# Half-array scores in a cross-attention, and a new order of work in the stages around it

**Trace summary.** The page is one execution under the profiler, slowest core; times in us unless marked ns, Lnnn a source line. Parts: engine busy times, 40 slices in busy tenths (PEclk is TensorE's granted clock), DMA queues, the critical chain, the costliest instruction groups (busy, mean ns, idle before and its releaser), DMA issues. The chain is left out here.

```text
span 686.1 us, 9045 instructions
## 1 busy us (share of the span) xinstructions
PE 591.5 (86%) x3213; PEld 341.8 (50%) x3213; DVE 469.4 (68%) x1020; ACT 326.8 (48%) x515; POOL 95.5 (14%) x96
## 2 busy tenths in 40 slices
PE   3998799989688998799998478998989989897775
PEld 3443477866444555446666223554535445354434
DVE  2476465765748885544445789889898998982865
ACT  2334345533345554132221365776767767653640
POOL 1001222110164440100000200101101011000100
PEclk9999799999969999799999589999999999998657
DMA  8100000000030000410100600000000000000000
GB/s 312 12 0 0 1 1 2 1 1 1 1 93 1 1 2 2 155 28 20 31 15 1 181 0 0 1 1 1 0 1 0 1 0 1 0 0 1 1 0 32
DMA packets 11000, 15.50 MB, mean 23 GB/s; under 512 B 2768, under 2 KB 7760, under 8 KB 10704
## 3 DMA queue, kind: packets, MB, share of 16 engines
q1 hardware_dynamic: 10960, 14.97, 7.0%
HBM read 14.44 MB, written 0.52 MB: 22 GB/s over the span
## 5 line engine op out<-in xcount | busy, mean ns | idle before, releaser
L1592 PE MATMUL psum<-l_xnT,l_wqkv 128*128 128x512 f32 x96 | 51.6, 649 | 14.5 <-ACT l_q L1483 6.2
L1406 DVE TENSOR_TENSOR l_r<-l_r,l_t 128x1024 f32<-128x1024 f32 x48 | 57.2, 1220 | 0.1
L1406 DVE TENSOR_TENSOR l_t<-l_q 128x1024 f32<-128x1024 f32 (+1 forms) x32 | 55.5, 1753 | 0.4 <-ACT l_q L1483 0.4
L1313 POOL TENSOR_TENSOR rstd<-rstd,nhalf 128x4 f32<-128x4 f32 x16 | 24.5, 1532 | 213.1 <-DVE rstd L1350 213.1
L1078 ACT ACTIVATE m_sg<-psum 128x512 f32<-128x512 f32 x32 | 19.0, 597 | 59.4 <-PE psum L1176 59.4
L1483 ACT ACTIVATE l_q<-psum,l_cols 128x512 f32<-128x512 f32 x48 | 32.8, 683 | 26.0 <-PE psum L1592 26.0
L1112 DVE TENSOR_TENSOR m_fT<-m_sg,psum 128x512 f32<-128x512 f32 x32 | 21.9, 688 | 32.8 <-ACT m_sg L1078 32.8
L1175 PE MATMUL psum<-xT,m_wg 128*128 128x512 f32 x64 | 34.7, 625 | 1.5 <-DVE m_fT L1112 1.5
L1592 PEld LDWEIGHTS psum<-l_xnT,l_wqkv 128*128 128x128 f32 x96 | 17.5, 202 | 36.5 <-issue 22.9
L862 DVE TENSOR_REDUCE x_max<-psum 128x4 f32<-128x512 f32 x32 | 21.9, 686 | 18.0 <-PE psum L969 18.0
L1184 PEld LDWEIGHTS psum<-m_wd,m_fT 128*128 128x128 f32 x256 | 30.8, 192 | 6.7 <-issue 6.7
(11 more groups left out here) (263 smaller groups left out, 1273.9 us busy)
## 6 DMA issues: line engine op xcount, KB each, us to landing
l_wqkv<-in_lwqkv_dram SPq DMA_DIRECT2D x4, 384.0 KB, 5.1
m_wg<-in_mwg_dram SPq DMA_DIRECT2D x8, 128.0 KB, 2.3
m_wu<-in_mwu_dram SPq DMA_DIRECT2D x8, 128.0 KB, 2.5
m_wd<-in_mwd_dram SPq DMA_DIRECT2D x1, 1024.0 KB, 6.9
l_wf<-in_lwf_dram SPq DMA_DIRECT2D x4, 256.0 KB, 5.4
l_wm<-in_lwm_dram SPq DMA_DIRECT2D x1, 1024.0 KB, 8.2
xres<-in_x_dram SPq DMA_DIRECT2D x1, 512.0 KB, 3.6
p_wkT<-in_pwkT_dram SPq DMA_DIRECT2D x1, 512.0 KB, 4.1
```

Of the source, the lines that this page charges most:

```text
L1313: pool.tensor_tensor(S.rstd[:, h], S.rstd[:, h], S.nhalf[:, 0:HB], ALU.pow).then_inc(N.rstd, 1)
L1406: dve.tensor_tensor(out, x, y, op).then_inc(ham, 1)
L1592: pe.matmul(psum[:, Q_BANK[n]], wqkv[:, l, ORDER[n]], xnT[:, h], start=True, stop=True).then_inc(q_in, 1)
```

**Starting point.**

- time, median of 3: 688.21 us (687.16 to 689.73)
- profiled execution: 687.9 us
- its span: 686.1 us
- TensorE busy: 591.5 us (86%)
- VectorE busy: 469.4 us (68%)
- ScalarE busy: 326.8 us (48%)
- GpSimd busy: 95.5 us (14%)

**Task.**

```python
x = x + performer(ln(x))        # ends in: out1 + elu(out1 @ W1 + b1) @ W2 + b2, then a layer norm
# second: 16 heads of 8 channels
qh, kh, vh = heads(q @ Wq.T + bq), heads(k @ Wk.T + bk), heads(v @ Wv.T + bv)
attn = softmax(einsum('bhqd,bhkd->bhqk', qh, kh) * 8 ** -0.5, axis=-1)
x = x + einsum('bhqk,bhkd->bhqd', attn, vh) @ Wo.T + bo
x = x + experts(ln(x))
# fourth: four layers
for i in range(4):
    x = x + attention(ln1(x))   # q, k, v as quaternions (x, diff, roll, cos(x)), two Hamilton
                                # products, a spectral filter, a projection
    x = x + gelu(ln2(x) @ fc_w + fc_b) @ mproj_w + mproj_b
x = x + masked_cross_attention(ln(x))
x = x + routed_experts(ln(x))
```

**Change tried.** In the Performer's end the order of the second half's hidden blocks against the first half's changes on three engines. In the cross-attention the key copy also negates and scales the keys, the scores use 64 partitions of both operands, and the groups are taken in the order 0, 2, 1, 3, so that neighbours lie in different halves. VectorE shifts every other group only; for the others ScalarE shifts inside the exponential, one instruction a head. The masked keys are half as large. In the layers some products, copies and Hamilton steps stand at other places, and one of two filler products is left out.

```diff
 # the Performer's end: VectorE
             ffn_dve.scale(dve, 1, 1, xhat[:, half(1)])
+            ffn_dve.negative(dve, 0, 2)
             ffn_dve.shift(dve, 1, 1)
-            for f in range(2, PFB):
-                ffn_dve.negative(dve, 0, f)
-            for f in range(2, PFB):
-                ffn_dve.gather(dve, 0, f)
+            ffn_dve.negative(dve, 0, 3)
+            ffn_dve.gather(dve, 0, 2)
+            ffn_dve.negative(dve, 1, 0)
+            ffn_dve.gather(dve, 0, 3)
...
 # TensorE
-            ffn_pe.bias(pe, 0)
-            ffn_pe.stream(pe, 0)
-            ffn_pe.down(pe, 0, 0, 2)
             ffn_pe.bias(pe, 1)
             ffn_pe.turn(pe, 1, 0)
             ffn_pe.stream(pe, 1)
...
+                ffn_pe.hidden(pe, 1, f, BANK[1][f])
+            ffn_pe.bias(pe, 0)
+            ffn_pe.stream(pe, 0)
+            ffn_pe.down(pe, 0, 0, 2)
...
 # the cross-attention: VectorE
-                    dve.tensor_reduce(mx[:, j, k * XHC:(k + 1) * XHC], s, AX.X, ALU.max).then_inc(mxr, 1)
...
+                    dve.tensor_reduce(mn[:, j, h], s, AX.X, ALU.min).then_inc(mnr, 1)
+                    if i % 2 == 0:
+                        dve.wait_ge(mnr, n * XC + (i + 1))
+                        dve.tensor_tensor(e[:, j, h], mn[:, j, h, None].broadcast_to([P, XHC, P]), s, ALU.subtract).then_inc(sub, 1)
...
 # ScalarE
+                    if i % 2 == 0:
...
+                        m = act.activation(ap, ap, ACT.Exp)
+                    else:
+                        act.wait_ge(mnr, n * XC + (i + 1))
+                        for r in range(XHC):
+                            h = k * XHC + r
+                            m = act.activation(e[:, j, h], psum[:, k, r * P:(r + 1) * P], ACT.Exp, bias=mn[:, j, h:h + 1], scale=-1.0)
...
 # TensorE
+                    if n:
+                        pe.wait_ge(sub, (n - 1) * XC // 2 + first // 2 + 1)
+                        pe.wait_ge(ex, (n - 1) * XC + first + XB)
+                    for k in GROUPS[first:first + XB]:
+                        rows_, c_ = slice(k // XB * XR, k // XB * XR + XR), k % XB * XHC
+                        pe.matmul(psum[:, k], qT[rows_, n * P:(n + 1) * P], km[rows_, j, c_:c_ + XHC].rearrange("p h n -> p (h n)"),
+                                  start=True, stop=True).then_inc(s_in, 1)
...
 # the layers
-WARM = 2
+WARM = 1
...
 # VectorE
+                        dve.wait_ge(dif, u * 3 + 3)
+                        hamilton(u, 12, 15)
                         dve.wait_ge(q_out, u * NQ + NQ)
-                        dve.wait_ge(dif, u * 3 + 3)
-                        hamilton(u, 12, 16)
+                        hamilton(u, 15, 16)
...
 # ScalarE
+                    if o is not None:
+                        take_norm(o, second_norm(o), LW2, LB2)
+                    if u is not None:
                         take_q(u, 4)
                     if o is not None:
-                        take_norm(o, second_norm(o), LW2, LB2)
                         switch(ACT.Gelu)
                         gelu(o)
                     if u is not None:
-                        take_q(u, 5)
...
                         cosine(u, 2)
+                        take_q(u, 5)
...
 # TensorE
-                        project(u, 2, 4)
-                        reduce(u, 1)
-                        project(u, 4, NQ)
+                        project(u, 2, 3)
                     if o is not None:
                         bias(o, 1, 7)
+                    if u is not None:
+                        project(u, 3, 4)
+                        reduce(u, 1)
+                        project(u, 4, 5)
...
                         reduce(u, 2)
+                        project(u, 5, NQ)
```

More of the change, by code:

```diff
@@ L456, in slot @@
         def slot(n, j):
+            if n == LATE - 1:
+                dve.wait_ge(xo, HB + XO0)
+                ffn_dve.statistics(dve, 0, 0, xhat[:, 0:HB])
             shift_q(n + 1, 1 - j)
@@ L459, in slot @@
             if n == LATE - 1:
-                dve.wait_ge(xo, HB + XO0)
-                ffn_dve.statistics(dve, 0, 0, xhat[:, 0:HB])
-            if n == LATE:
                 ffn_dve.scale(dve, 0, 0, xhat[:, 0:HB])
@@ L681, in finish @@
             ffn_dve.scale(dve, 1, 1, xhat[:, half(1)])
+            ffn_dve.negative(dve, 0, 2)
             ffn_dve.shift(dve, 1, 1)
-            for f in range(2, PFB):
-                ffn_dve.negative(dve, 0, f)
-            for f in range(2, PFB):
-                ffn_dve.gather(dve, 0, f)
+            ffn_dve.negative(dve, 0, 3)
+            ffn_dve.gather(dve, 0, 2)
+            ffn_dve.negative(dve, 1, 0)
+            ffn_dve.gather(dve, 0, 3)
+            ffn_dve.negative(dve, 1, 1)
+            ffn_dve.gather(dve, 1, 0)
+            ffn_dve.negative(dve, 1, 2)
+            ffn_dve.gather(dve, 1, 1)
+            ffn_dve.negative(dve, 1, 3)
             dve.wait_ge(y_in, 1)
             ffn_dve.statistics(dve, 2, 0, y0)
[L689 to L693, removed]
+            ffn_dve.gather(dve, 1, 2)
+            ffn_dve.gather(dve, 1, 3)
             ffn_dve.scale(dve, 2, 0, y0)
@@ L747, in finish @@
             pe.wait_ge(L["in_row"], 80)
+            ffn_pe.bias(pe, 1)
+            ffn_pe.turn(pe, 1, 0)
+            ffn_pe.stream(pe, 1)
+            for f in range(2):
+                if f:
+                    pe.wait_ge(hmr, f + 2)
+                ffn_pe.hidden(pe, 1, f, BANK[1][f])
             ffn_pe.bias(pe, 0)
@@ L750, in finish @@
             ffn_pe.down(pe, 0, 0, 2)
[L751 to L757, removed]
+            pe.wait_ge(hmr, 4)
+            ffn_pe.hidden(pe, 1, 2, BANK[1][2])
+            ffn_pe.hidden(pe, 1, 3, BANK[1][3])
             ffn_pe.down(pe, 0, 2, PFB)
-            ffn_pe.hidden(pe, 1, 3, BANK[1][3])
             ffn_pe.down(pe, 1, 0, PFB)
@@ L781, in finish @@
                 ffn_act.positive(act, 0, f)
+            ffn_act.exp(act, 0, 2)
             act.wait_ge(S.in_x0, 16 * 10)
+            act.activation(S.x0nbk[:], S.x0cols[:, 1:2], ACT.Copy, scale=NEG).then_inc(S.nbk_made, 1)
+            act.wait_ge(S.nbk_made, 1)
             for h in range(2):
                 act.wait_ge(S.k_psum, h + 1)
-                act.activation(S.x0kT[:, h * HALF:(h + 1) * HALF], psum[:, 4 + h], ACT.Identity, bias=S.x0cols[:, 1:2]
+                act.activation(S.x0kT[:, h * HALF:(h + 1) * HALF], psum[:, 4 + h], ACT.Identity, bias=S.x0nbk[:], scale=NEG
                                ).then_inc(S.kT_made, 1)
             ffn_act.turned(act, 1, 0)
[L788 to L791, removed]
+            ffn_act.exp(act, 0, 3)
+            for f in range(PFB):
                 ffn_act.positive(act, 1, f)
-                ffn_act.exp(act, 1, f - 1)
+                if f:
+                    ffn_act.exp(act, 1, f - 1)
             ffn_act.exp(act, 1, PFB - 1)
@@ L800 @@
 XH, XD = 16, 8
+NEG = -float(XD) ** -0.5
 XC = 4
@@ L805 @@
 DIVIDE, OUTPUT, RESIDUAL = 1, 3, 3
+XB, XR = 2, 64
+XHB = XH // XB
+GROUPS = (0, 2, 1, 3)
 def stage_cross0(nc, S, A):
@@ L818, in stage_cross0 @@
         wide1 = sb("x_wide_ones", [P, XHC * XWIDE])
-        km = sb("x_km", [P, 2, XH, P])
-        mx = sb("x_max", [P, 2, XH])
+        km = sb("x_km", [P, 2, XHB, P])
+        mn = sb("x_min", [P, 2, XH])
         e, eT = sb("x_e", [P, 2, XH, P]), sb("x_eT", [P, 2, XH, P])
@@ L825, in stage_cross0 @@
             "x_zero", "x_ones", "x_v_psum", "x_v", "x_q_psum", "x_qT", "x_x_bo"))
-        kmr, s_in, mxr, sub, ex, t_in, t_out, o_in, rd, o_out, y_in, y_out = (sem(n) for n in (
-            "xl_km", "xl_s_psum", "xl_max", "xl_e_sub", "xl_e", "xl_eT_psum", "xl_eT", "xl_o_psum", "xl_rden",
+        kmr, s_in, mnr, sub, ex, t_in, t_out, o_in, rd, o_out, y_in, y_out = (sem(n) for n in (
+            "xl_km", "xl_s_psum", "xl_min", "xl_e_sub", "xl_e", "xl_eT_psum", "xl_eT", "xl_o_psum", "xl_rden",
             "xl_attT", "xl_y_psum", "xl_x"))
-        S0, E0, T0, Y0 = 2 * XC, XC, 2, 2
+        S0, T0, Y0 = 2 * XC, 2, 2
         with nc.Block() as block:
@@ L850, in _ @@
                     pool.wait_ge(s_in, n * XC + XC)
-                    pool.tensor_tensor(km[:, n % 2], kT[:, None, n * P:(n + 1) * P].broadcast_to([P, XH, P]),
-                                       S.headmask[:, :, None].broadcast_to([P, XH, P]), ALU.mult).then_inc(kmr, 1)
+                    pool.tensor_tensor(km[:, n % 2], kT[:, None, n * P:(n + 1) * P].broadcast_to([P, XHB, P]),
+                                       S.headmask[:, :, None].broadcast_to([P, XHB, P]), ALU.mult).then_inc(kmr, 1)
             @block.vector
@@ L857, in _, with shift @@
                 dve.wait_ge(S.in_x0, 16 * 10)
-                def shift(n, j, k):
-                    s = psum[:, k].rearrange("p (h n) -> p h n", h=XHC)
-                    dve.wait_ge(s_in, n * XC + (k + 1 + S0))
-                    dve.tensor_reduce(mx[:, j, k * XHC:(k + 1) * XHC], s, AX.X, ALU.max).then_inc(mxr, 1)
[L863 to L866, removed]
+                def shift(n, j, i):
+                    k = GROUPS[i]
```

(42 more changed lines are left out.)

**Forecast.** The prediction took TensorE to set the pace in the cross-attention, with VectorE and ScalarE waiting on each other at the Performer's end and VectorE on down products in the layers: 688.2 - 12 - 2 - 4 = 670 us, range 660 to 682.

**Effect.** The edit saved 4.0% of the run time.

The changed kernel takes 661.31 us (661.1 to 661.95), against 688.85 us for the kernel before in the same comparison: ratio 0.9602, interval 0.9585 to 0.962. Its profiled execution took 661.13 us, its span is 659.4 us. That is 27.5 us less, where 18 were forecast.

The account below looks back on a forecast made before the run.

Parts of the forecast that it names:

- all three named causes: Half arrays in the cross-attention, interleaved hidden blocks at the Performer's end, and the sixth projection moved in the layers.
- 12 us for the cross-attention: Cross-attention: half-array score products and fewer VectorE subtractions bring a block to 6.5 us, 12 us gained.
- 2 for the Performer's end: Performer's end: interleaving the second half's hidden blocks earlier returns 2 to 3 us of waits; 2 entered the sum.
- 4 for the layers: Layers: moving the sixth projection behind the down products starts them earlier, cutting VectorE's 14.5 us wait; 4 us counted.
- The half arrays decide most of it: Cross-attention: score products side by side in two array halves were to decide most of the whole gain.
- now ends near the next round's start: Layers: the moved copy of the sixth projection ends late in the round, so only 4 us were counted.
- 1.1 was assumed: Cross-attention, ScalarE: a group of four short exponentials costs between 0.63 and 2.5 us, taken as 1.1.
- TensorE loses about 2.1 us a block: Cross-attention: if half-array pairs overlap, TensorE's 4.2 us of score products a block falls by about 2.1 us.
- 8.0 to 6.5 was assumed: Cross-attention: a block falls from 8.0 to 6.5 us, with VectorE and ScalarE near 5.9 us plus waits.
- 8 x 1.5: Cross-attention: eight batch blocks, each 1.5 us shorter, make the 12 us gained.

**Why the prediction held, and where its sizes were off.**

The kernel was forecast at 670 us, with 660 to 682 as the range; it took 661.31, near the low end. The direction and all three named causes were right. The three sizes were not: 12 us for the cross-attention, 2 for the Performer's end and 4 for the layers, against 8.0, 4.8 and 11.1 measured, and 3.0 more came from a stage that nothing in the code touched. The 4.0 us too much in one term covered part of the 9.9 too few in the other two, so that the sum came out nearer than its terms were; that part is luck. "The half arrays decide most of it" did not hold: they carry 8.0 of the 26.7 us between the profiled spans.

**The layers are the main cause, and were sized at a third.** 11.1 of the 26.7 us come from them, 10.5 of these from six rounds that became 1.75 us shorter each. (A round is one half of the batch in one layer. In five profiled kernels with these layers every round is 27.17 us, and the stage is 244.8 to 247.0 us; the rest of the spread lies in its first and last stretches.) What did it: two products of TensorE, the sixth projection and the bias, 0.86 and 1.05 us to the next instruction's start, stood between the second norm and its transposes, and the feed-forward behind them delayed the down products that VectorE waited for. With just these two put back, a round went from 27.17 to 28.99 us (28.92 before), the layers from 244.8 to 257.4 us and the kernel to 674.03 us. With the filler (a product whose result nobody reads) and the old order of the Hamilton steps put back instead, VectorE's wait stayed at 0.6 us a round, the round grew by 0.25 us only, and the layers took 249.0 us. The new order of ScalarE's copies was not put back by itself, so its share is not known. The prediction named the moved projection and VectorE's wait of 14.5 us for the down products, but put it at seven rounds, where the row counts six waits, and held that ScalarE's copy of that projection, which moved along, "now ends near the next round's start", so it counted 4 us. It took nothing back: the wait fell by 1.8 us a round and the round by 1.75. The bias product, which moved as well, was not counted. The timeline of the changed kernel shows the transposes (L1603) right behind the norm:

```profile
460.69 1.12 DVE L1380 TENSOR_SCALAR xhat<-l_x,mv,rstd 128x128 f32<-128x128 f32 x4 [0.37 <-POOL rstd L1338]
461.07 1.02 PE L1620 MATMUL psum<-l_xnT,l_wqkv 128*128 128x512 f32 x2
461.93 0.60 PE L1603 MATMUL psum<-ident,xhat 128*128 128x128 f32 x4
...
470.83 0.89 DVE L1368 BATCH_NORM_STATS2 stats<-psum 128x6 f32<-128x128 f32 x4 [0.62 <-PE psum L1669]
```

From the norm's last block (461.81) to the transposes is 0.1 us, where it had been 1.9.

**The half arrays do run side by side, and are nearly all of the cross-attention's gain.** A pair is two score products that TensorE is given one behind the other. With the two products of a pair in the same half, nothing else changed (the masked keys stayed half as large), the stage took 85.8 us against 78.4, and 86.3 before the change. With all subtractions back on VectorE and the half arrays kept, it took 79.1. So moving subtractions from VectorE into ScalarE's exponentials is worth 0.7 us. Its price on ScalarE was sized well: a group of four short exponentials took 1.16 us, where 1.1 was assumed.

**The gain per block was oversized.** "TensorE loses about 2.1 us a block" halved its busy time of 4.2 us. Busy time counts the tail of each pass beside the next engine work; the time until the next instruction starts is what a product costs. A full product cost 0.86 us before (started at 240.03, the next work at 240.89), so a pair 1.72. An overlapping pair costs 1.06 (222.07 to 223.13 below). Two pairs save about 1.3 us, not 2.1. The Trainium skill, on the page TensorEngine Tiling (Array Packing), section Overview, Theoretical Speedup, gives up to 2 times for a contraction of at most 64; the trace gives 1.72 / 1.06 = 1.6 against the full array, and 1.91 / 1.06 = 1.8 against the same halves in turn.

**On top came a loop, and blocks that do not count.** A block, one of the stage's eight batches, went from 8.24 to 6.97 us, where 8.0 to 6.5 was assumed. Around the block the waits close a loop, seen in the changed kernel's timeline:

```profile
221.48 0.66 PE L1001 MATMUL psum<-ident,x_e 128*128 128x128 f32 x4
...
222.07 1.13 PE L993 MATMUL psum<-x_km,x_qT 64*128 64x512 f32 x4
...
223.13 0.49 PE L1022 MATMUL psum<-x0w,x_attT 128*128 128x128 f32 x2
223.23 0.69 DVE L874 TENSOR_REDUCE x_min<-psum 128x4 f32<-128x512 f32 x1 [0.32 <-PE psum L993]
...
223.95 0.69 DVE L877 TENSOR_TENSOR x_e<-x_min,psum 128x512 f32<-128x512 f32 x1
...
224.68 0.63 ACT L934 ACTIVATE x_e<-x_e 128x512 f32<-128x512 f32 x1 [1.81 <-DVE x_e L877]
...
225.21 0.58 ACT L945 ACTIVATE x_eT<-psum 128x512 f32<-128x512 f32 x1
...
225.84 0.43 PE L1014 MATMUL psum<-x_eT,x_v 128*32 128x128 f32 x8 [0.30 <-ACT x_eT L945]
```

Scores, minimum (the scores are negated now), subtraction, exponential, the fourth copy and the next values follow each other with no slack. With ScalarE's fourth copy moved ahead of its third exponential the block fell to 6.61 us and TensorE was busy in 14.00 of 14 us. So TensorE still sets nearly all of the pace, and the loop costs 0.36 us. Finally, "8 x 1.5" counted eight blocks. Only five intervals are full ones (5 x 1.27 = 6.4 us); up to the first division the stage gained 2.0 us (30.53 to 28.51) and behind the last full block it lost 0.4 us (14.57 to 15.00).

**The Performer's end was undersized.** With the old order back, that stage took 191.3 us, against 186.1 with the new one (185.5 to 187.7 over the runs that share its code), and the waits of 5.1 and 4.6 us between VectorE and ScalarE were back. The forecast took 2 us of them into its sum; 4.8 came back. The same code of this stage spread over 2.2 us in those runs, so the 4.8 is known to about 1 us.

**3.0 us are not shown to belong to the change.** The experts' stage, not touched, fell from 99.44 to 96.48 us. Its length went with TensorE's granted clock in its second 8 us, counted from the first statistics. The eight profiled kernels, with the same code in this stage:

| kernel | clock in the second 8 us | stage, us |
|---|---|---|
| changed kernel | 1.00 | 96.48 |
| fourth copy moved | 1.00 | 96.48 |
| the two products put back | 1.00 | 96.48 |
| all shifts on VectorE | 1.00 | 96.47 |
| Performer's old order | 0.79 | 97.76 |
| pairs in the same half | 0.79 | 97.78 |
| kernel before | 0.59 | 99.44 |
| filler and Hamilton order put back | 0.57 | 99.45 |

The last differs from the changed kernel only in the layers, which come later. So the 3 us follow from where the clock fell, and no line of the change is shown to set that. The four timed runs of the changed kernel lie within 0.9 us, so it seems to meet the shorter length each time; only one of them was profiled. Without the 3 us the change is worth some 24 us.

**What to carry to other kernels.**

A wait at the consumer is bought back at the instruction that stands, in program order, between a ready operand and its first use: look on the producing engine for work that could as well run later, and count all of it. Price a product by the start of the next instruction, not by its busy time, before halving it, and add what each switch between the full and the half array costs; and count only the full rounds of a pipeline. Date the stages of every run by a common instruction before a total is credited to a change: here stages with the same code moved by 3 us.

**What was not expected of the hardware.**

Going from the full array to a half and back cost time at both ends of a pair, and nothing inside it. With both products of a pair in one half, the pair held TensorE 1.91 us, against 1.72 for two full products at the same granted clock of 1.00. Of its four passes, the first started at 223.79 and the others as follows (each line from a window of its own):

```profile
224.32 0.59 PE L993 MATMUL psum<-x_km,x_qT 64*128 64x512 f32 x1
...
224.75 0.59 PE L993 MATMUL psum<-x_km,x_qT 64*128 64x512 f32 x1
...
225.18 0.59 PE L993 MATMUL psum<-x_km,x_qT 64*128 64x512 f32 x1
```

The two middle steps are 0.43 us, as long as a pass on the full array (240.03 to 240.46 to 240.89 in the kernel before). Only the first step, 0.53, and the one from the last pass to the next full-array work, 0.52 (to 225.70), are longer. In the overlapping pair of the changed kernel two passes start within 0.01 us of each other, and the next two 0.53 us later:

```profile
222.07 0.70 PE L993 MATMUL psum<-x_km,x_qT 64*128 64x512 f32 x2
...
222.60 0.59 PE L993 MATMUL psum<-x_km,x_qT 64*128 64x512 f32 x2
```

Its 1.06 us are thus two steps of 0.43 and the same 0.2 us at the ends: the passes themselves ran two at a time, and the ends are what leaves 1.6 of a factor of 2. Ahead of a pair, the last transpose also held TensorE 0.20 us instead of 0.11. A full product ahead of the narrower value products (128*32) likewise took 0.95 us, not 0.86 (241.33 to 242.28 in the kernel before). Why the ends cost this was not separated.

TensorE's clock at a stage's start differs between runs of the same code there. In the changed kernel the first 8 us of the experts were granted 0.79 on average and the second 1.00; with the filler and Hamilton order put back, 1.00 and then 0.57, where 0.50 would be the lower level, 1.2 GHz, throughout (columns: length, PE busy, clock, DMA share, GB/s):

```profile
265.52:273.52 8.00, 5.38 (x26) 1.00 0.71 225
273.52:281.52 8.00, 8.00 (x16) 0.57 0.26 107
```

Ahead of it TensorE had been busy 5.38 of 8 us at full clock. In the changed kernel the slow stretch came earlier, over that first part, where fillers run and VectorE's norm sets the pace, and the products behind it ran at 2.4 GHz. The last stage shows the same kind of difference, 19.8 us in three of the profiled kernels, 20.7 in one and 22.2 in four. What sets the moment of the fall was not tried.
